# The skip term of a state-space layer: x weighted by D on GpSimd ahead of the scan, then added by transposes

**Profiler page.** How to read it: one execution, slowest core, us unless ns; L and a number is a source line. 1 busy time by engine, 2 the same in 40 slices (tenths; PEclk the granted TensorE clock), 3 DMA queues, 4 the chain that set the end, 5 groups by cost and what they waited for, 6 DMA issues and landing times. The chain is left out here.

```text
span 2480.0 us, 39266 instructions
## 1 busy us (share of the span) xinstructions
PE 2162.3 (87%) x13502; PEld 1502.3 (61%) x13503; DVE 1699.5 (69%) x2628; ACT 1335.0 (54%) x2582; POOL 1333.6 (54%) x1028
## 2 busy tenths in 40 slices
PE   8895878988988885799977699999998479999998
PEld 3442777878878774799964333444435246666666
DVE  7997999899999997555557789988984741111100
ACT  5776898788898884322214456666665111111110
POOL 1545999899898892477756313333334023343333
PEclk9996999999999998899987789999999679999999
DMA  6457446126125114544446623334311513333322
GB/s 203 138 207 279 128 129 230 35 69 229 52 92 192 50 43 161 135 72 73 71 88 136 148 44 70 70 82 83 71 47 56 197 43 71 70 71 74 72 51 26
DMA packets 195650, 257.67 MB, mean 104 GB/s; under 512 B 50129, under 2 KB 141073, under 8 KB 195346
## 3 DMA queue, kind: packets, MB, share of 16 engines
q1 hardware_dynamic: 166210, 216.47, 28.9%
q0 software_dynamic: 29280, 39.11, 9.8%
HBM read 169.53 MB, written 92.74 MB: 106 GB/s over the span
## 5 line engine op out<-in xcount | busy, mean ns | idle before, releaser
L1261 DVE TENSOR_TENSOR_SCAN scan_ring<-scan_ring,banks 128x1024 f32<-128x1024 f32 x240 | 539.3, 2275 | 34.9 <-ACT scan_ring L1170 22.7
L1381 POOL TENSOR_TENSOR scan_ring<-scan_ring,scan_c_all 128x1024 f32<-128x1024 f32 x192 | 450.2, 2373 | 51.1 <-DVE scan_ring L1261 50.4
L2513 ACT ACTIVATE attn_pt<-banks 128x1024 f32<-128x1024 f32 (+3 forms) x384 | 290.9, 810 | 171.4 <-PE banks L2461 169.7
L1159 ACT ACTIVATE scan_scaled<-mamba_duT,mamba_bT 128x128 f32<-128x128 f32 x1024 | 312.6, 389 | 67.6 <-PE banks L946 66.9
L2404 POOL TENSOR_SCALAR_AFFINE_SELECT attn_pt<-attn_pt 128x256 f32<-128x256 f32 x256 | 102.7, 407 | 332.8 <-ACT attn_pt L2513 330.1
L996 PE MATMUL banks<-all_ident,scan_ring 128*128 128x128 f32 x2048 | 267.0, 274 | 0.8 <-POOL scan_ring L1381 0.8
L3300 POOL DMA_INDIRECT out<-ffn_y,ffn_ids x64 | 105.3, 1646 | 268.4 <-DVE ffn_y L3249 257.3
L3249 DVE TENSOR_TENSOR ffn_y<-banks,ffn_gates 128x512 f32<-128x512 f32 x31 | 21.4, 691 | 328.0 <-PE banks L2988 321.3
L2535 DVE TENSOR_REDUCE attn_m_lo<-banks 128x1 f32<-128x512 f32 (+3 forms) x368 | 224.9, 654 | 28.9 <-PE banks L2426 21.9
L996 PEld LDWEIGHTS banks<-all_ident,scan_ring 128*128 128x128 f32 x2048 | 235.5, 141 | 11.4 <-POOL scan_ring L1381 1.5
L2426 PE MATMUL banks<-attn_K,attn_Q 96*128 96x512 bf16 (+3 forms) x768 | 233.9, 342 | 7.5 <-DVE attn_mask L2525 6.8
(11 more groups left out here) (364 smaller groups left out, 4104.0 us busy)
## 6 DMA issues: line engine op xcount, KB each, us to landing
scan_c_all<-scratch_bc SPq DMA_DIRECT2D x48, 512.0 KB, 13.4
ffn_w<-in_e_w SPq DMA_DIRECT2D x16, 1024.0 KB, 5.5
attn_Q<-scratch_q SPq DMA_DIRECT2D x96, 128.0 KB, 4.1
mamba_kept<-scratch_bc SPq DMA_DIRECT2D x20, 512.0 KB, 9.4
scratch_x<-front_xc SPq DMA_DIRECT2D x8, 1024.0 KB, 5.5
scratch_z<-front_zs SPq DMA_DIRECT2D x8, 1024.0 KB, 7.7
scan_xc<-scratch_x SPq DMA_DIRECT2D x16, 512.0 KB, 5.5
scan_zs<-scratch_z SPq DMA_DIRECT2D x16, 512.0 KB, 4.2
```

Of the source, the lines that this page charges most:

```text
L1159: op = act.activation(scaled[:, t, :], duT[:, t, :], ACT.Copy, scale=bT[:, t, i:i + 1])
L1261: dve.tensor_tensor_scan(own, decay, drive, 0.0, ALU.mult, ALU.add).then_inc(scanned, 1)
L1381: pool.tensor_tensor(own, own, c_of(s), ALU.mult).then_inc(weighed, 1)
L2513: act.activation(pt[:, at % 4, 2 * pair:2 * pair + 2, 0:width], PS[:, ST + 2 * pair:ST + 2 * pair + 2, 0:width], ACT.Exp, scale=HD ** -0.5 ...
```

**Timings so far.**

| what | value |
|---|---|
| median of 3 runs | 2480.64 us (2479.23 to 2482.69) |
| the profiled execution, its span | 2481.67 us, 2480.0 us |
| input stage, up to the first instructions of the scan stage | 0 to 234.17 us |
| scan stage, to its last group | 234 to 945 us |
| busy in 290 to 600 us (310 us) | TensorE 262.27, VectorE 287.37, ScalarE 271.16, GpSimd 281.86 |
| the skip term's matmuls (L985) | 256 records, 32.7 us |
| the first of the early loads for the scan (L237) | issued at 199.06 us |

**Reference program.**

```python
xz = hidden_states @ in_proj_w                     # 256 -> 2 x 512
x, z = jnp.split(xz, 2, axis=-1)
...
x = jax.nn.silu(acc + conv_b)                      # acc: causal convolution, 4 taps
x_dbl = x @ x_proj_w
dt_low, Bm, Cm = jnp.split(x_dbl, [DT_RANK, DT_RANK + D_STATE], axis=-1)
dt = jax.nn.softplus(dt_low @ dt_proj_w + dt_bias)
A = -jnp.exp(A_log)
def step(h, inp):                                  # 16 states for each of 512 channels
    u_t, dt_t, B_t, C_t = inp
    h = jnp.exp(dt_t[:, :, None] * A) * h + dt_t[:, :, None] * B_t[:, None, :] * u_t[:, :, None]
    return (h, jnp.einsum('bdn,bn->bd', h, C_t))
...
y = jnp.swapaxes(y, 0, 1) + D_param * x            # the skip term
y = y * jax.nn.silu(z)
return y @ out_proj_w
```

**Patch.** GpSimd multiplies x by D in place in `norm_front`, after du of the chunk is made; for the last chunk, whose du VectorE makes, it follows that. The store of x moves from the head of a step to its tail, behind the store of du, two steps later. GpSimd waits for the scan's weights before its first step. In the scan, D on a diagonal is gone, with the four operations that made it, and `skip_term` transposes x against the identity.

```diff
--- before.py
+++ after.py
@@ -124,7 +124,7 @@
         n = Names(nc, ctx, "front")
         PS, X, ident = g["PS"], g["X"], g["ident"]
         w_in, w_x, w_dt, taps, cbias, w_in_loads, loads = weights
-        rows_of, a_neg, _, _, scan_loads = for_scan
+        rows_of, a_neg, d_par, _, scan_loads = for_scan
         HALVES = SEQ // BANK
         TC = CH // P
         CHAIN = 9
@@ -165,6 +165,7 @@
         norm_dve, norm_act, norm_pool = n.sem("norm_dve"), n.sem("norm_act"), n.sem("norm_pool")
         t_psum, t_act, t_dve = n.sem("t_psum"), n.sem("t_act"), n.sem("t_dve")
         last_dt, last_du = n.sem("last_dt"), n.sem("last_du")
+        dx_done = n.sem("dx_done")
         block = ctx.enter_context(nc.Block())
         NIN, CBANK, DTBANK = 3, 3, 4
 
@@ -252,19 +253,21 @@
                         sp.dma_start(chunk_of("dt", c), lw[:, :, :]).then_inc(out_dt, 16)
                         sp.wait_ge(du_done, MT * (c + 1))
                         sp.dma_start(chunk_of("du", c), du[:, :, :]).then_inc(out_du, 16)
+                        sp.wait_ge(dx_done, MT * (c + 1))
+                        sp.dma_start(chunk_of("x", c), xc[:, c % XS, :, :]).then_inc(out_x[c % XS], 16)
                     else:
                         for m in range(0, MT, 2):
                             sp.wait_ge(last_dt, m + 2)
                             sp.dma_start(chunk_of("dt", c)[:, m:m + 2, :], lw[:, m:m + 2, :]).then_inc(out_dt, 16)
                             sp.wait_ge(last_du, m + 2)
                             sp.dma_start(chunk_of("du", c)[:, m:m + 2, :], du[:, m:m + 2, :]).then_inc(out_du, 16)
+                        sp.wait_ge(dx_done, MT * (c + 1))
+                        sp.dma_start(chunk_of("x", c), xc[:, c % XS, :, :]).then_inc(out_x[c % XS], 16)
                 if mid(q):
                     c = q - 1
                     sp.wait_ge(xd_copied, c + 1)
                     sp.dma_start(dram["bc"][:, c * CH:(c + 1) * CH], xd[0:NBC, c % 2, :]).then_inc(out_bc[c % 2], 16)
                 if head(q):
-                    sp.wait_ge(silu_x, MT * (q + 1))
-                    sp.dma_start(chunk_of("x", q), xc[:, q % XS, :, :]).then_inc(out_x[q % XS], 16)
                     sp.wait_ge(z_done, MT * (q + 1))
                     sp.dma_start(dram["z"][q * CH:(q + 1) * CH, :].rearrange("(t p) d -> p t d", p=P),
                                  zs[:, q % 2, :, :]).then_inc(out_z[q % 2], 16)
@@ -397,7 +400,6 @@
                 act.wait_ge(conv_step, NTAP * (MT * q + m + 1))
                 if m == 0 and q >= XS:
                     act.wait_ge(out_x[q % XS], 16 * (q // XS))
-                    act.wait_ge(du_done, MT * (q - XS + 1))
                 act.activation(xc[:, q % XS, m, :], conv[:, m, :], ACT.Silu).then_inc(silu_x, 1)
 
             def silu_z(q, m):
@@ -628,7 +630,11 @@
                     pool.tensor_scalar(xn[:, c % 2, i, :], X[:, tile, :], rstd[:, tile:tile + 1], nmr[:, tile:tile + 1],
                                        ALU.mult, ALU.add).then_inc(norm_pool, 1)
 
+            def weigh_x(c, m):
+                pool.tensor_scalar(xc[:, c % XS, m, :], xc[:, c % XS, m, :], d_par[:, m:m + 1], None, ALU.mult).then_inc(dx_done, 1)
+
             normalise(1)
+            scan_loads.wait(pool)
             for q in STEPS:
                 if head(q + 2):
                     normalise(q + 2)
@@ -636,6 +642,9 @@
                     continue
                 c = q - 2
                 if c == NCH - 1:
+                    for m in range(MT):
+                        pool.wait_ge(last_du, m + 1)
+                        weigh_x(c, m)
                     continue
                 for m in range(MT):
                     pool.wait_ge(ln_done, MT * c + m + 1)
@@ -647,6 +656,9 @@
                 for m in range(MT):
                     pool.wait_ge(dt_done, MT * c + m + 1)
                     pool.tensor_tensor(du[:, m, :], lw[:, m, :], xc[:, c % XS, m, :], ALU.mult).then_inc(du_done, 1)
+                for m in range(MT):
+                    pool.wait_ge(du_done, MT * c + m + 1)
+                    weigh_x(c, m)
 
 
 
@@ -693,7 +705,7 @@
     with ExitStack() as ctx:
         n = Names(nc, ctx, "scan")
         PS, X, ident = g["PS"], g["X"], g["ident"]
-        _, a_neg, d_par, w_out, _ = weights
+        _, a_neg, _, w_out, _ = weights
         POOL_S, ACT_S = SCAN_POOL, SCAN_ACT
         NP, NA, NG = len(POOL_S), len(ACT_S), len(SCAN_DIAG)
         NV = NST - NP - NA - NG
@@ -702,7 +714,6 @@
         pick, turn, bT, duT = early.pick, early.turn, early.bT, early.duT
         dt, du = (early.dt, n.sb("dt1", [P, SEQ])), (early.du, n.sb("du1", [P, SEQ]))
         xc, zs = n.sb("xc", [P, SEQ]), n.sb("zs", [P, TPB, P])
-        d_diag = n.sb("d_diag", [P, MT, P])
         c_all = n.sb("c_all", [P, NST - EARLY_C, SEQ])
         ring = n.sb("ring", [P, RING, SEQ])
         diag = n.sb("diag", [P, NG - 1, TPB, P])
@@ -710,7 +721,7 @@
         scaled = n.sb("scaled", [P, TPB, P])
 
         dt_in = [early.dt_in, n.sem("dt_in1")]
-        x_in, z_in, d_made, x_used = n.sem("x_in"), n.sem("z_in"), n.sem("d_made"), n.sem("x_used")
+        x_in, z_in, x_used = n.sem("x_in"), n.sem("z_in"), n.sem("x_used")
         b_psum = n.sem("b_psum")
         c_in = early.c_in + [n.sem(f"c_in{i}") for i in range(EARLY_C, NST)]
         b_in = [early.b_in]
@@ -976,14 +987,12 @@
             def skip_term(b, m):
 
                 G = b * MT + m
-                if G == 0:
-                    pe.wait_ge(d_made, MT)
-                else:
+                if G:
                     pe.wait_ge(gated, HALVES * G)
                 pe.wait_ge(x_in, 16 * (G + 1))
                 for t in range(TPB):
-                    mm = pe.matmul(PS[:, YB + t // 4, t % 4 * P:(t % 4 + 1) * P], xc[:, t * P:(t + 1) * P], d_diag[:, m, :],
-                                   start=t % 4 == 0, stop=False, skip_group_check=True)
+                    mm = pe.matmul(PS[:, YB + t // 4, t % 4 * P:(t % 4 + 1) * P], xc[:, t * P:(t + 1) * P], ident[:, :],
+                                   is_transpose=True, start=t % 4 == 0, stop=False, skip_group_check=True)
                 mm.then_inc(x_used, 1)
 
             def sum_states(b, m, s):
@@ -1380,8 +1389,6 @@
                     own = ring[:, u % RING, :]
                     pool.tensor_tensor(own, own, c_of(s), ALU.mult).then_inc(weighed, 1)
 
-            for m in range(MT):
-                pool.tensor_scalar(d_diag[:, m, :], ident[:, :], d_par[:, m:m + 1], None, ALU.mult).then_inc(d_made, 1)
             groups(pool, group)
             for k in range(2):
                 first, last = rows_of_tile.groups[k]
```

**Forecast.** The prediction took VectorE to set the pace in the scan, with transfers backed up at the input stage's end. It summed 8 us less and 5 to 6 more to 2 to 3 us less: 2478 us, range 2470 to 2486.

**After the run.** The kernel needs nearly the same time, 0.27% more.

| | median, us | runs |
|---|---|---|
| before | 2479.45 (2476.99 to 2483.79) | 15 |
| changed | 2486.29 (2482.01 to 2489.85) | 15 |

The ratio is 1.0027, with a 95% interval of 1.0019 to 1.0034: 0.27% slower, 6.8 us. The profiled execution has a span of 2487.0 us against 2480.0 us. The forecast was 2478 us, with a range of 2470 to 2486 us.

A forecast was written before the change was run, and what follows sets the result against it.

The forecast's parts named there:

- The scan, forecast at 8 us less: Scan stage: single-pass skip term takes 1.0 us less a group, of which 0.55 us arrives over 15 groups: 8 us less.
- VectorE's wait at the end of the chain: Scan: a 0.91 us wait in every group, after skip term, transposes of state 5, and ScalarE's scaling and decays.
- In the middle it has room: Middle of the input stage: GpSimd has room for its multiplications by D there, but not at the end.
- One multiplication at 1.1 us: Input stage: each of GpSimd's four multiplications by D a chunk costs about 1.1 us, 4.4 us together.
- The queue, forecast at 2 to 3.5 us: End of input stage: SyncE waits 4.4 us more, early scan loads start some 3 us later, costing 2 to 3.5 us.
- The last store, forecast at 2.5 us: End of input stage: last x goes out as a full 1 MB store at about 231.4, moving the end by 2.5 us.
- The strongest way to the other side: Rival: scan keeps its wait through ScalarE's chain or busy GpSimd and gives 2 us; input stage loses 7: 2485.5 us.

**Why the prediction was wrong.**

The forecast was 2478 us, no change to speak of: 8 us less in the scan, 5 to 6 us more in the input stage, and at most 2486 us. Measured were 2486.29 us against 2479.45 us: the scan gave 7.0 us and the input stage took 13.1 more.

**The main cause of the outcome.** GpSimd's multiplications by D lengthen the input stage by more than the single passes save in the scan. The scan stage went from 707.2 to 700.2 us, and the input stage ended 13.1 us later. With the multiplications left out and everything else of the change kept, the scan began at 236.7 us, not 247.3, and the kernel took 2474.85 us.

**The scan, forecast at 8 us less: right in mechanism and near in size.** The step was that the skip term's eight products shrink by 1.0 us a group, but that only about 0.55 us arrives, since the transposes behind them also wait for a scan of VectorE. The skip term went from 2.05 to 1.09 us, the transposes then waited 0.23 us for that scan, and VectorE's wait at the end of the chain fell from 0.91 to 0.40 us. The prediction had this wait in every group; it stood in eleven. In four others a wait of 0.38 or 0.43 us went away in its stead, so that about 0.5 us a group was gained all the same. With this part of the change alone the kernel took 2472.46 us, 6.9 us less, and the scan stage lasted 700.1 us, which was within 0.4 us the same in every kernel that had it.

**"In the middle it has room": the step that failed.** GpSimd had idle time there, and the prediction took work in idle time to be free. But VectorE has next to no idle time in the middle of the input stage, and its operations that read two tensors of SBUF, or cast one in SBUF to bf16, took about 0.4 us longer each where GpSimd multiplied beside them: 0.41 us became 0.80 to 0.85, 0.68 became 1.05. In each step five such operations split B and C into bf16 parts. In four steps they took 3.7 to 4.1 us instead of 2.7 to 2.8, 4.7 us more in all, and VectorE's last convolution began at 200.1 us and not 195.0. The prediction had put this term at nothing, and it is 4.7 of the 13.1 us. It was shown by making the multiplications wait for those five operations, on top of a later store of x: the same work at another time, the operations back at 2.7 us, the last convolution at 193.8 us, and a kernel of 2475.17 us where it had been 2481.71 us. (Some 0.9 us of that is no loss undone: the wait also freed one split from GpSimd's normalisations, which had slowed it in the kernel before.) The Trainium skill has the rule (SBUF — State Buffer, § Who interferes with whom): VectorE's second read interface is GpSimd's only one, an instruction of VectorE contends when it has two SBUF inputs or runs in a mode that uses both ports, and not otherwise. By that rule, the traces agree in who is slowed: the convolution's lines, which read one tensor from SBUF and keep the sum in PSUM, held their 0.75 and 0.80 us under the same multiplications. The casts have only one input, in SBUF, and were slowed; that they run in a mode with both ports no run here shows. The traces differ in how: by the same section of the Trainium skill the later of two waits until the other's whole instruction is over, and under multiplications of 1.55 us and more the slowed operations lost less than 0.45 us; the measurement decides.

The price could have been read in the kernel before, from the timelines of GpSimd and VectorE:

```profile
106.13 2.93 POOL L628 TENSOR_SCALAR mamba_kept<-all_X,front_rstd,front_nmr 128x256 f32<-128x256 f32 x4
...
107.01 0.92 DVE L566 TENSOR_TENSOR front_bc_rest<-front_xd,mamba_bc_parts 32x512 f32<-32x512 f32 x1
107.97 0.67 DVE L568 CAST front_bc_mid<-front_bc_rest 32x512 bf16<-32x512 f32 x1
...
204.46 5.76 POOL L643 TENSOR_TENSOR front_lw<-front_lw,front_less 128x512 f32<-128x512 f32 x4 [8.88 <-DVE front_less L557]
...
206.05 1.64 DVE L566 TENSOR_TENSOR front_bc_rest<-front_xd,mamba_bc_parts 32x512 f32<-32x512 f32 x1
207.72 1.37 DVE L568 CAST front_bc_mid<-front_bc_rest 32x512 bf16<-32x512 f32 x1
```

Under GpSimd's normalisations, a cast that takes 0.41 us elsewhere took 0.67 and a subtraction of 0.68 us took 0.92; the five operations of that step took 3.67 us. Under tensor products, which ran beside VectorE's last split, at 205 to 212 us, two of the three casts took 1.37 us and the subtractions 1.64.

**One multiplication at 1.1 us: mis-sized, it was 1.66.** The price was scaled from GpSimd's normalisations, four of half the width in 2.16 us. That row was the wrong one, since they multiply and add in one instruction. The multiplication alone, with a scalar of each partition, also stood in the trace before, for the diagonals of D:

```profile
234.22 2.35 POOL L1384 TENSOR_SCALAR scan_d_diag<-all_ident,mamba_d_par 128x128 f32<-128x128 f32 x4 [17.50 <-POOLq L123]
```

These are four of a quarter of the width, 0.59 us each, longer than a normalisation of twice their width, 0.54. Four of the full width took 6.2 us at their fastest. Why the form with one operation is the slower one wasn't tried.

**The queue, forecast at 2 to 3.5 us: right in mechanism, a little small.** SyncE issues in program order, and now stood before the early loads for the scan until chunk 5 was multiplied, 6.8 us and not 4.4. With each store of x a step later, the early loads went out at 201.5 us and not 209.1, ScalarE waited 4.07 us for dt's store to land and not 8.25, and the scan began 4.6 us earlier, of which ScalarE's wait makes 4.2 us.

**The last store, forecast at 2.5 us: right within half a microsecond.** With the multiplications left out and x stored in full at the end, the scan began 2.5 us later than in the kernel before; from the end of VectorE's last products to the scan it was 2.9 us more. With the multiplications, VectorE's last products were slowed by the same overlap as well (0.69 us became 1.06 in three of four), which made 1.1 us more.

So the 13.1 us are, by the marks of the two traces: 5.15 us up to the last convolution (4.7 of them behind the first multiplication; the other 0.46 were there at 62 us, before any, and without multiplications two other runs had this mark 0.6 us to either side of the kernel before), 4.25 us more up to the work on the last chunk (9.40 less 5.15), 1.1 us in that work, and 2.6 us from there to the scan (6.76 us where it was 4.14).

**The strongest way to the other side** was named as a scan that keeps its wait, with an input stage 7 us longer, at 2485.5 us. It took GpSimd to be busy for 40 of the 42 us of a group; over 290 to 600 us it was 38 of 42 (281.86 of 310 us), and it did not take the wait's place. The time came out near that of this rival by luck: the scan gave nearly what it was to give, and the input stage lost nearly twice as much as the rival had.

**What to carry to other kernels.**

Idle time of an engine is room only if nothing that the work touches on the way is another engine's: before work is moved to GpSimd, look at what VectorE runs in the same microseconds, and whether it has two inputs in SBUF or a cast there. If it has, and VectorE sets the pace, put the work under VectorE's operations on PSUM; one wait did this here, and the input stage ended 5 us earlier. With that wait and the later store of x, the kernel was 4.2 us faster than the one before the change (2475.17 against 2479.32 us). In a queue that issues in order, let nothing that waits for new work stand ahead of loads that the next stage needs, and take an operation's price from a row of the very same form.

**What the runs showed of the hardware that had not been expected.**

On GpSimd a multiplication by a scalar of each partition took 0.59 us at 128x128 and 1.55 us at 128x512 in f32 at its fastest, while a multiplication and addition in one instruction took 0.55 us at 128x256. The loss of VectorE depended on what GpSimd ran: a cast of 0.41 us took 0.67 us under normalisations of 128x256, about 0.8 us under those multiplications, and 1.37 us under products of two tensors.
